# Expert numbers kept in registers, a column-tiled gate, an earlier row copy and layer norms shared by two engines in a mixture-of-experts and attention kernel

**Profiler page.** How to read it: one execution, slowest core, us unless ns; L and a number is a source line. 1 busy time by engine, 2 the same in 40 slices (tenths; PEclk the granted TensorE clock), 3 DMA queues, 4 the chain that set the end, 5 groups by cost and what they waited for, 6 DMA issues and landing times.

```text
span 845.0 us, 21514 instructions
## 1 busy us (share of the span) xinstructions
PE 687.3 (81%) x7410; PEld 406.7 (48%) x7410; DVE 581.9 (69%) x1371; ACT 442.4 (52%) x798; POOL 310.8 (37%) x528
## 2 busy tenths in 40 slices
PE   2829888737665998999999999999998876398886
PEld 1718777624321333433334433344433376187775
DVE  6483333387676997999999999999994085834332
ACT  1204444315222776777777777777777722044443
POOL 5017753433222322333223433224433220277533
PEclk9999999967675999999999999999999995599998
DMA  9543310086731001111011111011100020433100
GB/s 299 124 122 105 97 39 26 30 203 219 242 125 47 25 27 46 48 49 36 16 46 49 47 48 27 25 47 49 48 5 4 2 76 25 125 104 97 36 29 26
DMA packets 61619, 59.96 MB, mean 71 GB/s; under 512 B 9241, under 2 KB 49033, under 8 KB 61516
## 3 DMA queue, kind: packets, MB, share of 16 engines
q1 hardware_dynamic: 56396, 45.74, 18.9%
q0 software_dynamic: 5120, 12.85, 5.2%
HBM read 34.74 MB, written 23.73 MB: 69 GB/s over the span
## 4 chain that ended last, share of the span: by engine, by line
PE 53%; DVE 22%; ACT 12%; issue 6%; DMA 3%; POOL 3%; POOLq 0%; SPq 0%; DVEq 0%; ACTq 0%
PE ps L814 13%; DVE mxb L645 12%; PE ps L1355 11%; ACT arena L1282 9%; PE ps L771 8%; PE ps L795 6%; PE ps L765 4%; PE ps L1316 3%; PE ps L738 2%; PE ps L824 2%; DVE stats L1093 2%; DVE z_sb L1113 1%; ACT arena L568 1%; PE ps L901 1%; PE ps L1330 1%
## 5 line engine op out<-in xcount | busy, mean ns | idle before, releaser
L645 DVE TENSOR_REDUCE mxb<-ps 128x4 f32<-128x512 f32 x576 | 357.7, 683 | 31.5 <-PE ps L771 27.4
L568 ACT ACTIVATE arena<-ps 128x1024 f32<-128x1024 f32 (+3 forms) x384 | 297.1, 814 | 97.1 <-PE ps L795 91.4
L814 PE MATMUL ps<-arena 128*32 128x256 f32 (+3 forms) x3072 | 183.2, 336 | 5.0 <-POOL arena L531 3.8
L1282 ACT ACTIVATE arena<-ps,arena 128x128 f32<-128x128 f32 x312 | 89.2, 369 | 153.9 <-PE ps L1355 153.9
L531 POOL TENSOR_SCALAR_AFFINE_SELECT arena<-arena 128x256 f32<-128x256 f32 x256 | 101.4, 406 | 125.6 <-ACT arena L568 122.8
L771 PE MATMUL ps<-arena 56*128 56x128 bf16 (+2 forms) x1280 | 116.9, 270 | 21.1 <-DVE mxb L645 18.4
L795 PE MATMUL ps<-arena 59*128 59x512 bf16 (+3 forms) x768 | 122.6, 331 | 7.5 <-ACT arena L568 3.8
L1355 PE MATMUL ps<-zT,arena 128*128 (+1 forms) x624 | 92.5, 293 | 24.7 <-ACT arena L1282 23.8
L814 PEld LDWEIGHTS ps<-arena 128*32 128x32 f32 x3072 | 66.5, 108 | 83.4 <-issue 60.7
L771 PEld LDWEIGHTS ps<-arena 56*128 56x128 bf16 x1280 | 50.2, 96 | 101.5 <-DVE mxb L645 78.3
L1355 PEld LDWEIGHTS ps<-zT,arena 128*128 128x128 f32 x624 | 78.5, 197 | 38.9 <-issue 38.4
(11 more groups left out here) (161 smaller groups left out, 610.8 us busy)
## 6 DMA issues: line engine op xcount, KB each, us to landing
arena<-k_d SPq DMA_DIRECT2D x32, 224.0 KB
arena<-q_d SPq DMA_DIRECT2D x224, 32.0 KB
k_d<-arena SPq DMA_DIRECT2D x16, 384.0 KB, 3.8
rows_d<-z_sb SPq DMA_DIRECT2D x8, 544.0 KB, 5.7
q_d<-arena SPq DMA_DIRECT2D x8, 384.0 KB, 3.0
x_sb<-in_L_attn_x_dram SPq DMA_DIRECT2D x4, 512.0 KB, 5.9
w_sb<-in_L_ffn_w_dram SPq DMA_DIRECT2D x1, 2048.0 KB, 8.4
rows_d<-in_L_attn_x_dram SPq DMA_DIRECT2D x1, 2048.0 KB, 11.6
```

What stands on the lines that cost most here:

```text
L568: act.activation(prob[:, t % PRING, g, :, 0:n], ps[:, 2 * g:2 * g + 2, 0:n], ACT.Exp, scale=SCALE).then_inc(exp_done[g], 1)
L645: v.tensor_reduce(outs, ins, AX_X, ALU.max).then_inc(ring_free, 1)
L814: mm = pe.matmul(ps[32 * h:32 * h + 32, PV_BANK, CW - n + lo:CW - n + hi], v_aug[:, r, j, h, :], prob[:, t % PRING, h // 2, h % 2, lo:hi], ...
L1282: gelu = act.activation(hT[:, n % 2, k, :], ps[:, 2 + n % 2, k * P:(k + 1) * P], ACT.Gelu, bias=w1_now[:, n % 2, F + k:F + k + 1])
```

**Old kernel.**

- median of three runs: 844.03 us (841.32 to 848.4)
- profiled execution, its own time: 846.74 us
- span of its trace: 845.0 us
- TensorE matmul busy: 687.3 us (81%)
- VectorE busy: 581.9 us (69%)
- ScalarE busy: 442.4 us (52%)
- GpSimd busy: 310.8 us (37%)
- mean granted TensorE clock: 0.927

**Task.**

```python
def ffn(x):                               # x: 4096 x 128
    logits = (x @ wg_red.T) @ wg_unit.T   # 4096 x 8
    gates = softmax(logits)
    idx, score = argmax(gates), max(gates)
    for e in range(8):
        h = gelu(x @ w1[e] + b1[e])       # 512 hidden features
        out += (idx == e) * (h @ w2[e] + b2[e])
    return out * score

x = x + 0.5 * ffn(layernorm(x))
x = x + attention(layernorm(x))           # causal, with low-rank additions to its weights
x = x + 0.5 * ffn(layernorm(x))
```

**Patch.** Four things are done.

- Registers: TensorE and VectorE load each visit's expert number once, a step ahead, and keep it for the second use. On TensorE the load now stands behind the up product's matmuls and ahead of the down product's.
- Gate in quarters: the gate matrix is padded with zeros to 32 columns and is the stationary operand; the four transposed tiles of a group are streamed against it into four bands of 32 partitions. ScalarE copies the 128 x 128 result, and TensorE transposes it, so that it stands by token. VectorE reads the logits where they are in PSUM, with no copy first.
- Input rows: the 2 MB copy of the input into the rows that are gathered is issued behind the expert weights, ahead of the small loads.
- Norms: VectorE forms -mean * rstd for eight tiles and writes the first four normalised tiles; ScalarE writes the second four as x * rstd + shift. Each engine has its semaphore.

```diff
+        def expert_of(eng, n):
+            return eng.value_load(etab[0:1, n:n + 1], min_val=max(0, n - NT + 1), max_val=min(n, E - 1))
...
             for g in range(NG):
-                pe.wait_ge(z_ready, NG * n + g + 1)
+                pe.wait_ge(z_ready[g % 2], NG // 2 * n + g // 2 + 1)
...
+        def normalise_odd(act, n, g):
+            act.wait_ge(shift_done, 4 * n + g + 1)
+            for a in range(8 * g + G4, 8 * g + 8):
+                z = act.activation(z_sb[:, a, 0:C], x_sb[:, a, :], ACT.Identity, bias=shift[:, a:a + 1], scale=rstd[:, a:a + 1])
+            z.then_inc(z_ready[1], 1)
...
             sp.dma_start(w2_sb[:], w2.rearrange("e (k p) c -> p e k c", p=P)).then_inc(w2_in, DMA)
+            sp.dma_start(rows_d[:, CZ:ROW], x_rows).then_inc(x_out, DMA)
...
-            sp.dma_start(rows_d[:, CZ:ROW], x_rows).then_inc(x_out, DMA)
...
             def normalise(n, g):
                 v.wait_ge(root_done, 4 * n + g + 2)
-                for a in range(8 * g, 8 * g + 8):
+                G = slice(8 * g, 8 * g + 8)
+                v.scalar_tensor_tensor(out=shift[:, G], in0=mean[:, G], scalar=-1.0, in1=rstd[:, G],
+                                       op0=ALU.mult, op1=ALU.mult).then_inc(shift_done, 1)
+                for a in range(8 * g, 8 * g + G4):
                     z = v.tensor_scalar(z_sb[:, a, 0:C], x_sb[:, a, :], mean[:, a:a + 1], rstd[:, a:a + 1], ALU.subtract, ALU.mult)
...
-                put(v.tensor_copy(logit[:], ps[:, 7, 0:NT * E].rearrange("p (a e) -> p a e", e=E)))
-                own()
-                put(v.tensor_reduce(gmax[:, 0, :], logit[:], AX_X, ALU.max))
+                found = ps[:, 6:8, :].rearrange("p b (t q) -> p (b t) q", q=GQ)[:, :, 0:E]
+                put(v.tensor_reduce(gmax[:, 0, :], found, AX_X, ALU.max))
...
+                expert = {0: expert_of(v, 0)}
                 def step(s):          # VectorE
                     if s < NV:
-                        e = v.value_load(etab[0:1, s:s + 1], ...)
                         if s >= 2:
                             v.wait_ge(gelu_done, base + s - 1)
-                        v.tensor_copy(w1_now[:, s % 2, :], w1_sb[:, bass.ds(e, 1), :]...
+                        v.tensor_copy(w1_now[:, s % 2, :], w1_sb[:, bass.ds(expert[s], 1), :]...
...
+                    if s + 1 < NV:
+                        expert[s + 1] = expert_of(v, s + 1)
                     u = s - 2
                     if u >= 0:
-                        at_e = v.value_load(etab[0:1, u:u + 1], ...)
+                        at_e = expert.pop(u)
...
+            def take_logits(f, g):    # ScalarE
+                act.wait_ge(logit_mul, NG * f + g + 1)
+                act.copy(lgT[:, g % 2, :], ps[:, 4 + g % 2, 0:P]).then_inc(logit_got, 1)
...
             def gate(f, n):           # TensorE
-                def logits(g):
-                    pe.wait_ge(zt_got, NG * n + g + 1)
-                    for a in range(G4 * g, G4 * g + G4):
-                        mm = pe.matmul(ps[:, 7, a * E:(a + 1) * E], zT[:, a * P:(a + 1) * P], wgate[:], start=True, stop=True)
+                def quarters(g):
+                    pe.wait_ge(zt_got, NG * n + g + 1)
+                    for q in range(G4):
+                        t = G4 * g + q
+                        mm = pe.matmul(ps[GQ * q:GQ * (q + 1), 4 + g % 2, 0:P], wgate[:], zT[:, t * P:(t + 1) * P], start=True, stop=True)
+                    mm.then_inc(logit_mul, 1)
+                def by_token(g):
+                    pe.wait_ge(logit_got, NG * f + g + 1)
+                    at = g % (NG // 2) * P
+                    return pe.transpose(ps[:, 6 + g // (NG // 2), at:at + P], lgT[:, g % 2, :], ident[:])
                 for g in transposes(pe, n):
+                    if g >= 1:
+                        quarters(g - 1)
                     if g >= 2:
-                        logits(g - 2)
+                        by_token(g - 2)
...
                     n = s - 1         # TensorE, a step of the experts
                     if 0 <= n < NV:
-                        at_e = pe.value_load(etab[0:1, n:n + 1], ...)
                         pe.wait_ge(w1_got, base + n + 1)
                         pe.wait_ge(xt_got, f * NT + min(n, NT - 1) + 1)
...
                             mm = pe.matmul(ps[:, 2 + n % 2, k * P:(k + 1) * P], w1_now[:, n % 2, k * P:(k + 1) * P],
-                                           zT[:, bass.ds((n - at_e) * P, P)], start=True, stop=True)
+                                           zT[:, bass.ds((n - expert[n]) * P, P)], start=True, stop=True)
                         mm.then_inc(up_done, 1)
+                    if s < NV:
+                        expert[s] = expert_of(pe, s)
                     u = s - 2
                     if u >= 0:
-                        e = pe.value_load(etab[0:1, u:u + 1], ...)
+                        e = expert.pop(u)
```

More of the change, by code:

```diff
@@ L59, in macaron_kernel @@
     SHIFT = P.bit_length() - 1
+    GQ = P // G4
     assert P << SHIFT == P * P and CZ == C + E and ROW == CZ + C
@@ L184, in macaron_kernel @@
         w_all = sb("w_all", [P, 4 * C], F32)
-        wgate = sb("wgate", [P, E], F32)
+        wgate = sb("wgate", [P, GQ], F32)
         b_qkv = sb("b_qkv", [P, 3], F32)
@@ L207, in macaron_kernel @@
         rstd = sb("rstd", [P, NT], F32)
+        shift = sb("shift", [P, NT], F32)
         logit = sb("logit", [P, NT, E], F32)
@@ L244, in macaron_kernel @@
         MOE_AT = 2 * (4 * 2 * T // 2) + 4 * QT * P
+        lgT, _ = carve(MOE_AT, 2 * P)
+        lgT = lgT.rearrange("p (r c) -> p r c", r=2)
         rows_in, at = carve(0, NT * ROW)
@@ L335, in macaron_kernel @@
         bias_split = sem("bias_split")
-        z_ready, zt_put, zt_got = sem("z_ready"), sem("zt_put"), sem("zt_got")
+        z_ready = [sem("z_ready_even"), sem("z_ready_odd")]
+        shift_done, zt_put, zt_got = sem("shift_done"), sem("zt_put"), sem("zt_got")
         logits_done, gate_sub, gate_exp, onehot_done, counted = (
@@ L341, in macaron_kernel @@
         x_out, ones_out = sem("x_out"), sem("ones_out")
+        logit_mul, logit_got = sem("logit_mul"), sem("logit_got")
         slot_in = [sem(f"slot_in{r}") for r in range(RING)]
@@ L537, in attention_act @@
             act.wait_ge(small_in, SMALL_LOADS * DMA)
+            normalise_odd(act, 1, 0)
             tr = take_transposes(act, 1)
@@ L543, in attention_act @@
                         next(tr)
+                    if n // NCH + 1 < B:
+                        normalise_odd(act, 1, n // NCH + 1)
                 now = parts[:, n % PARTS_RING, :, :, :]
@@ L579, in attention_act @@
                 act.copy(zT[:, g * 512:(g + 1) * 512], ps[:, g % 2, :]).then_inc(yt_got, 1)
+                if g == NG - 3:
+                    normalise_odd(act, 2, 0)
+            normalise_odd(act, 2, 1)
         def prepare_attention(v, put, own):
@@ L942, in _ @@
             sp.dma_start(bp_all[:], b_proj.rearrange("(o c) -> o c", o=1).broadcast_to([P, C])).then_inc(small_in, DMA)
-            sp.dma_start(rows_d[:, CZ:ROW], x_rows).then_inc(x_out, DMA)
             def store_rows(f):
                 sp.wait_ge(score_done, f + 1)
-                sp.wait_ge(z_ready, NG * (2 * f + 1))
+                for half in range(2):
+                    sp.wait_ge(z_ready[half], NG // 2 * (2 * f + 1))
                 for g in range(4):
@@ L1083, in prepare @@
                 v.wait_ge(wprep_pe, 2)
-                v.tensor_copy(wgate[:], ps[:, 2, 0:E]).then_inc(wprep_got, 1)
+                put(v.memset(wgate[:], 0.0))
+                own()
+                v.tensor_copy(wgate[:, 0:E], ps[:, 2, 0:E]).then_inc(wprep_got, 1)
                 v.wait_ge(wprep_pe, 3)
@@ L1111, in normalise @@
                 v.wait_ge(root_done, 4 * n + g + 2)
-                for a in range(8 * g, 8 * g + 8):
+                G = slice(8 * g, 8 * g + 8)
+                v.scalar_tensor_tensor(out=shift[:, G], in0=mean[:, G], scalar=-1.0, in1=rstd[:, G],
+                                       op0=ALU.mult, op1=ALU.mult).then_inc(shift_done, 1)
+                for a in range(8 * g, 8 * g + G4):
                     z = v.tensor_scalar(z_sb[:, a, 0:C], x_sb[:, a, :], mean[:, a:a + 1], rstd[:, a:a + 1], ALU.subtract, ALU.mult)
-                    if a % G4 == G4 - 1:
-                        z.then_inc(z_ready, 1)
+                z.then_inc(z_ready[0], 1)
             def over_e(t):
@@ L1123, in route @@
                 v.wait_ge(logits_done, f + 1)
-                put(v.tensor_copy(logit[:], ps[:, 7, 0:NT * E].rearrange("p (a e) -> p a e", e=E)))
+                found = ps[:, 6:8, :].rearrange("p b (t q) -> p (b t) q", q=GQ)[:, :, 0:E]
+                put(v.tensor_reduce(gmax[:, 0, :], found, AX_X, ALU.max))
                 own()
-                put(v.tensor_reduce(gmax[:, 0, :], logit[:], AX_X, ALU.max))
-                own()
-                v.tensor_tensor(gtmp[:], logit[:], over_e(gmax[:, 0, :]), ALU.subtract).then_inc(gate_sub, 1)
```

(48 more changed lines are left out.)

**Effect.**

| | before | after |
|---|---|---|
| median | 842.67 us (839.98 to 848.4, 4 runs) | 779.81 us (777.57 to 789.87, 4 runs) |
| span of the trace | 845.0 us | 779.5 us |
| TensorE matmul busy | 687.3 us | 646.9 us |
| VectorE busy | 581.9 us | 562.9 us |
| ScalarE busy | 442.4 us | 463.8 us |

The account below looks back on a forecast made before the run. TensorE was taken to bound both gates and the experts. From 844 us, 17 us for gates and norms and 13 us for the experts came off, giving 814 us, range 801 to 830.

Parts of the forecast that it names:

- the term of 13 us for the experts: Experts: register load moved behind the up product should hide; 0.17 of 0.32 us gone, 39 x 2 x 0.17 = 13 us.
- The gates and norms: Both gates and projections: narrower stationary operand, VectorE's norm time halved, logits copy dropped; 7 + 8 + 2 = 17 us gained.
- The projections: Attention's projections: VectorE's time for normalised tiles halves, so work starts about 2 us earlier.
- The row copy: Copy of the input rows: off the path, so moving it gives nothing.
- The way to the other side: Norms and experts: ScalarE's norms held behind copies, plus a new TensorE stop; 856 us, slower given chance 0.03.
- Its first half: Norms: ScalarE, working in order, holds its norms behind copies whose transposes wait; no separate size given.
- Its second half: Experts: the held register costs TensorE a new 0.3 us stop between up and down products, 23 us in 78 visits.

**Why the prediction was right in direction and wrong in its size.**

**The main cause.** In the experts TensorE was held not by its array but by the issue of its instructions, and what filled that issue was the register load of the expert number, twice a visit (a visit is one pair of token tile and expert, 39 in each of the two expert blocks). Going from two loads to one a visit on both TensorE and VectorE shortens the two expert blocks by 43.1 of the 65.5 us that separate the two spans (110.6 to 88.8 us and 107.9 to 86.6 us). The rows of the load ahead of the up product in the kernel before (queue records of TensorE, not counted as busy; duration in ns as least/median/most), and the first row of the one ahead of the down product, show what a load costs:

```profile
L1349 PEldq TENSOR_LOAD <-etab x78: 296/301/499, 62.9 to 834.4; - x78
L1349 PEldq FUSED_REGOPS  x78: 146/151/165, 63.5 to 834.7; - x78
L1349 PEldq SEQ_ASSERT  x78: 18/18/24, 63.7 to 835.0; - x78
L1360 PEldq TENSOR_LOAD <-etab x78: 295/301/427, 65.2 to 836.6; - x78
```

In the visit at 122 us the first of these loads starts at 122.1 and its last record at 122.7 us, so 0.6 us a load. Two of them are 1.2 of the 2.65 us of a visit. In the queue one visit reads: the down product's load from 120.5 to 121.1 us, the up product's from 122.1 to 122.7, the next down product's load at 123.1. The profile does not say how much of the 1.4 us between the loads is issue and how much waiting; that the loads fill the visit is shown by the runs in which they were taken away or moved. The Trainium skill, "DMA: Bandwidth & Descriptors", section "Latency and other measured facts", gives about 600 ns as the floor of a `tensor_load`, and does not say whether the register work behind it is counted. The 0.30 us of the TENSOR_LOAD record alone lie below that, the 0.6 us with the register work come near it.

**Where the load stands makes no difference, how many there are does.** With both loads put behind the up product the kernel took 845.65 us, nothing gained; with one load in front of it 816.2, with one behind it 814.96. Issue runs ahead of the array: the down product's load at 120.5 to 121.1 us falls in the time in which the array works on the up product (weight loads from 120.42 to 121.39), and so shows no gap. But a visit cannot be shorter than the issue of all that is in it. The prediction took the gap in front of the up product for the cost of the load that stood there, and said that a load behind the up product is hidden. It was hidden from the timeline only: dropping just that load, and leaving the one at the gap, gave 28 us.

**Two engines, one after the other.** VectorE's loads, cut to one alone, gave nothing (ratio 1.0007): TensorE held the visit. TensorE's, cut to one alone, gave 29 us, 0.37 us of each of the 78 visits. With both cut, and the gates and norms that by themselves give 13 us, it is 63 us: about 20 us come only when both are cut. The first expert block shows it: 110.6 us before, 109.9 with VectorE's cut, 96.0 with TensorE's, 88.8 with both in the full change, whose other parts by themselves gave this block 0.7 us. This points to VectorE's loads as what holds the block at 96.0, but no run had both register parts without the gates and norms. That VectorE's loads do it by delaying the weight and tile copies that the up product waits for is read from the timeline of that kernel, and was not tried by itself. How much of the array was used between 85 and 115 us, all at granted clock 1.00, is in the table by stretches (busy time and count of TensorE's matmuls, then of its weight loads), for before, for TensorE's part alone, and for after:

```profile
85.00:115.00 30.00, 26.10 (x212) 23.72 (x210) 11.50 (x35) 13.69 (x48) 23.04 (x23) 1.00 0.29 83
```

```profile
85.00:115.00 30.00, 28.52 (x243) 26.90 (x241) 13.91 (x40) 15.12 (x54) 23.10 (x23) 1.00 0.29 83
```

```profile
85.00:115.00 30.00, 30.00 (x277) 29.82 (x276) 13.89 (x47) 17.22 (x61) 22.88 (x24) 1.00 0.23 68
```

Weight loads fill 23.72, 26.90 and 29.82 of 30 us: after the change the array is full, and the visit of 1.97 us is its own.

**The step that failed** is the term of 13 us for the experts. The prediction took the load ahead of the up product to cost the 0.32 us of idle time in front of it, took 0.17 us of that as gone in each of the 78 visits, and took the other load as hidden, so that it gave nothing. The runs show 0.55 us a visit (43.1 / 78), over three times as much. The 0.32 us were read from the idle time of the matmuls, whose ends are modelled, and not from that of the weight loads (0.51 us); they were then halved for register work that did not stay exposed; and the load that was taken as hidden cost as much as the other. TensorE's part alone gave 0.37 us a visit; VectorE's loads had no term at all. The direction and the instruction to blame, the register load, were right; that a load is free where no gap shows was wrong.

**The gates and norms** were forecast at 17 us: 7 for the first gate, 8 for the second, 2 for the projections, from a group of four tiles that would take 1.6 us instead of 2.46. The stretches gained 8.0 and 7.3 us at the two gates, so these terms held in size, partly by luck. In the first gate the groups do follow each other every 1.6 us (quarters from 19.91 to 27.96 us, five groups), but not because TensorE needs that long: its weight loads stood idle 0.90 us for ScalarE's normalised tiles ahead of the transposes at 27.37 us. Where nothing holds it, as late in the second gate, two groups' quarters start 1.05 us apart (666.62 and 667.67 us). And the clock has a part that the prediction did not name: in the old second gate TensorE was granted 0.50 from about 701 us to the end, in the new one 1.00 from about 661 us on. At the first gate the logits were there at 29.8 instead of 37.9 us and the tokens' order at 49.1 instead of 57.6, but now the stores of the normalised rows end last: the first gather starts 1.5 us behind the order, at 50.6, where it was 0.9 us before.

**The projections** were forecast at 2 us. From the attention's first moments to its first exponential the five kernels with the old norms took 92.2 to 95.7 us in their traces, the three with shared norms 90.3 to 92.2: about 3 us between the means. The rest of the attention, whose code is the same in all eight, took 409.9 to 416.7 us in no order that follows the kernels, so the 1.7 us gained there are not put down to the change. TensorE's mean granted clock over the first part was 0.68 in the slowest kernel (95.7 us) and 0.72 in the fastest with the old norms (92.2 us), so some of these 3 us may be the clock's; that was not tried.

**The row copy**, the 2 MB of input that now goes out before the small loads, was called off the path with nothing to give. It was off the path before; behind the shorter gate it is near it, and putting it back delayed the first gather by 1.9 us. This is small, and the whole time with it put back, 785.96 us against 779.81, is not clear of the spread.

**The way to the other side** (norms stuck behind ScalarE's copies, and a new stop of 0.3 us between up and down products, 856 us in all) did not come as a loss. Its first half is there in small: TensorE waits for ScalarE's norms in the first gate, 0.90 us at 27.37 us, and still the gate gains 8.0. Its second half is not: from up to down the weight loads take 0.92 us, less than the 1.00 before. Its 856 us also do not follow from its terms, as 844 + 23 - 17 is 850.

**What to carry to other kernels.**

Count what an engine has to issue in a loop, register loads and register arithmetic too, and hold the sum against the loop's period: if they are near each other, a load costs time wherever it stands, even where no gap shows. Here one load of 0.6 us less gave 0.37 us a visit, and 0.55 once the other engine's was gone too. Read TensorE's idle time from its weight loads. Where two engines feed each other in a ring, undo each engine's part by itself: one alone may show nothing, as VectorE's did here, and yet be worth some 20 us once the other is done.

**What was not expected of the hardware.**

- A load of one number from SBUF into a register, with its check, took about 0.6 us of TensorE's issue; the record itself says 0.30 us.
- The granted clock in the rows of the first 30 us does not tell TensorE's pace there. In the old first gate it reads 1.00, yet a transpose's matmul record took 421 ns and a gate weight load of 128 x 128 took 333 ns (medians), just as in the old second gate at 0.50. In the new first gate the transposes' records fell from 421 to 272 ns at about 23 us, with 1.00 on both sides; in the new second gate they took 272 ns at 1.00.
- A weight load of 128 x 32 took 108 ns (median) at 1.00 in the new second gate, against 192 ns for 128 x 128 in the experts at 1.00.
- One activation of ScalarE on a 128 x 128 tile with scale and bias from SBUF took 485 ns (mean), four in 1.65 us, where VectorE's four took 1.02 to 1.14 us: of the two, ScalarE ends last in the new norms.
